# A graph network's row pass and second convolution: bias sum moved to VectorE, squares summed by ScalarE, the sources' second form made where it is used

## The chip, the cores and the metric

One core of one Trainium2 chip. The metric is the device time of one execution in microseconds, median of several runs. TensorE, VectorE (DVE), ScalarE (ACT), GpSimd (POOL) and SyncE (SP) each run their own row of instructions and wait for each other on semaphores; SP and POOL issue most DMA transfers.

## The reference, cut to what matters

Four graph layers run over 100,000 nodes of 128 features with 25,000 edges (source, destination). Each is followed by a residual sum and a layer norm:

```
x = layernorm(x + relu(agg0 + bp + x))                         # attention; agg0 = 0 for a node without edges
x = layernorm(x + relu(rst @ W1 + b1) @ W2 + b2)               # rst = (1 + eps) * x + sum over incoming edges
x = layernorm(x + conv(conv(x)))   # conv(h) = h + relu((sum of weighted neighbours) @ W + b)
x = layernorm(x + elu(agg3 + bias))
```

Only nodes that some edge ends in gather anything. For all others the four layers are a function of the node's own row, and that is how the kernel computes them.

## The kernel before, in words

**The row pass** (`row_pass`, class `RowPass`, lines 660 to 1115) puts every row of x through the four layers as if it had no incoming edge. It works in units of 8 tiles (`UT`): 100 node units of 125 partitions x 8 rows (loaded from `x`, stored to `out`), then 25 source units of 128 x 8 rows, the rows of the edges' source nodes (loaded from `s[0]`), whose forms after the first, second and third layer are stored too (`s[1]`, `s[2]`, `s[3]`), and with them `sh`, the second form plus relu of the first convolution's bias (`conv_c1`). Buffers are double, by the unit's parity.

A unit u passes these steps, each an instruction or a few. GpSimd adds the bias, `rows_u` (line 752). VectorE makes `rows_t` = max(u, 0) + x (770), mean and variance sums (778 to 794). ScalarE takes the root (800), VectorE the inverse (806), ScalarE scales in rows of 128, `rows_x1` (827; 824 in source units). TensorE turns the rows (840), multiplies by the first matrix into `psT` (855) and by the second into `psO` (872, 873), with ScalarE's copies between (849, 861). ScalarE squares `psO` (883, three calls of 384, 384 and 256 columns) and copies two dot products per row (892); VectorE sums the squares, `rows_size` (899); ScalarE's root goes into `rows_mixer` (907). Small steps of 8 numbers a partition on VectorE and two roots on ScalarE follow: 913 to 918, root 932, 938 to 948, root 968, 985 to 994 (988 in source units), which end in the factor `gain`. The mixer is turned by TensorE (955), kept by VectorE (962), multiplied onto `psO` (978), and VectorE writes `rows_out` (1005, three calls).

The order on each engine is written out by hand: turn u of the loop issues steps of units u - 3 to u + 3. On VectorE: mean sums of u + 2 between the second and third steps of u - 2, then the gain and kept mixer of u - 2, the sum of squares of u - 1, first output of u - 2, `rows_t` of u + 3, the other outputs. On SyncE a turn is: store of the first form, load of u + 5 (725), store of u - 2 (731), store of gathered ends (1029), store of the second form (742, 744). On GpSimd: bias sum of u + 3, the second form's sum (761, source units only), then four indirect gathers of 128 rows of x (1059), which wait until the ends gathered two turns before are stored; there are 400, for the edges' sources and destinations, in the first 100 units.

**The two convolutions** (`convolution`, line 1599) run after the edge layer, over 25 pairs of chunks of 512 edges. SyncE loads a chunk of source rows into `src` (1633, four buffers), GpSimd overwrites the rows whose source node has an edge result by gathers from `table` (helper line 508, four a chunk), ScalarE scales by the edge's weight (1689), TensorE turns (1719), VectorE scans along equal destinations (1767), TensorE multiplies (1712), VectorE adds the table's own row (1744), and in the second convolution the residual (1749), mean sums and the norm's factors. A turn t works on pair t as `front`, t - 1 as `back`, t - 2 as `older`, and gathers t + 1 and loads t + 2. The second convolution loads its source rows from `sh`.

Of the kernel before, what the change touches and what calls it, by code (L numbers as in the profile page):

```python
# [27 lines left out]
ALU = mybir.AluOpType  # L28
ACT = mybir.ActivationFunctionType

D = 128
# [8 lines left out]
FOUND_EARLY = 100  # L40
FIRST, LAST, DEGREE = 0, 1, 2
# [26 lines left out]
def gnn_kernel(nc, n_nodes, n_edges, args, out):  # L68
# [15 lines left out]
    k.sh = scratch("sh", (k.slots, D))  # L84
    k.val = scratch("val", (k.slots, D))

    with ExitStack() as ctx:
# [34 lines left out]
        convolution(k, "conv1", k.s[2], k.d[2], None, "L2_gnn_W1", "b_conv1", k.dh)  # L122
        convolution(k, "conv2", k.sh, k.dh, k.d[2], "L2_gnn_W2", "b_conv2", k.d[3])
# [536 lines left out]
class RowPass:  # L660
# [3 lines left out]
              "x1T_kept", "hidden_ready", "hT_ready", "z_ready", "square_ready", "dots_kept", "size_ready", "sdz_ready", "rz_ready",  # L664
              "gap2_ready", "variance2", "sd2_ready", "r2_ready", "mix_ready", "mixT_ready", "mixT_kept", "dot3_ready", "gap3_ready",
              "variance3", "sd3_ready", "r3_ready", "rr_ready", "gain_ready", "full_ready", "out_ready",
              "shift_ready", "x2_ready", "stored_x2", "h1_ready", "stored_h1"]
    PAIRED = ["loaded", "stored_out", "stored_x1", "gathered", "stored_s0", "stored_d0"]

    def __init__(self, k, s, ctx, tag):  # L670
# [6 lines left out]
        def sb(name, shape):  # L677
            return ctx.enter_context(k.nc.sbuf_tensor(f"{tag}_{name}", shape, F32))
        self.x2, self.h1 = sb("x2", [D, UT, D]), sb("h1", [D, UT, D])
# [5 lines left out]
                                                     "dot3", "gap3", "var3", "sd3", "r3", "rr", "gain", "sum", "shift")}  # L685
# [52 lines left out]
    def store_second(self, sp, u):  # L738
        if self.has(u) and self.is_source(u):
            s, v = self.s, u - self.nodes  # L740
            sp.wait_ge(s["x2_ready"], v + 1)
            sp.dma_start(self.rows_of(self.k.s[2], None, u), self.x2[:]).then_inc(s["stored_x2"], 16)
            sp.wait_ge(s["h1_ready"], v + 1)
            sp.dma_start(self.rows_of(self.k.sh, None, u), self.h1[:]).then_inc(s["stored_h1"], 16)

    def add_bias(self, pool, u):
        if self.has(u):
            b, P = u % 2, self.height(u)
            pool.wait_ge(self.s["loaded"][b], 16 * (u // 2 + 1))
            if u > 1:  # L750
                pool.wait_ge(self.s["t_ready"], u - 1)
            pool.tensor_tensor(self.u[0:P, b], self.x[0:P, b], self.k.c["b_p"][0:P, 0:D].unsqueeze(1).to_broadcast([P, UT, D]),  # L752
                               ALU.add).then_inc(self.s["bias_added"], 1)

    def pool_conv(self, pool, u):
        if self.has(u) and self.is_source(u):
            s, v = self.s, u - self.nodes
# [1494 lines left out]
```

## Time and profile before

| | us |
|---|---|
| median of 3 runs (lowest, highest) | 3809.21 (3793.65, 3818.19) |
| the profiled execution | 3802.07 |
| its span, first to last instruction | 3800.3 |
| row pass | up to about 1440 |
| first convolution's gathers | 2532.8 to 2793 |
| second convolution's gathers | 2813.9 to 3086 |

The span is cut by stages with a barrier between, so each stage is read by itself. A row of the profile names the line of the kernel, the engine, the operation, output and inputs, how many, the time and the idle time before it with what ended it. A DMA share is the mean busy share of 16 DMA engines.

### The profile page before, as it was taken

Reading aid. Unit: us, or ns where it says so; the run is one execution under the profiler, and the core shown is the slowest. Engines: PE = TensorE matmul, PEld = TensorE weight load, DVE = VectorE, ACT = ScalarE, POOL = GpSimd, SP = SyncE. Lnnn points to the kernel's source line nnn. Section 1 sums busy time; section 2 is a strip of 40 time slices with the busy share of each in tenths; the row PEclk is TensorE's granted clock in tenths of the full one; section 3 lists DMA queues with packets and bytes.
Section 4 is the critical chain, followed back from the end, with each engine's and each line's share of the span. In section 5 each row is a group of like instructions: output and inputs, shape, how many; then the busy total and the mean of one; then the engine's idle time right before and its main releaser. Section 6 shows DMA issues by size and latency. Waiting matters only on the chain. (4 is left out here: it accounts for less than half of the span.)

```text
span 3800.3 us, 50385 instructions
## 1 busy us (share of the span) xinstructions
PE 2973.1 (78%) x13792; PEld 2097.3 (55%) x13793; DVE 2509.2 (66%) x6721; ACT 1770.8 (47%) x4660; POOL 2108.8 (55%) x1808
## 2 busy tenths in 40 slices
PE   4999999999998896884674567869878869982984
PEld 3666666666666664553453334535545549971552
DVE  5888788888888988998893345543336650028884
ACT  3666666666666660010673334432225533320885
POOL 4666666666664330000786776537767747750676
PEclk9888888888888888997887788875655556765555
DMA  2444455444457774442773223335547655531441
GB/s 89 141 142 143 142 142 143 140 143 142 142 151 226 225 210 135 129 132 73 197 205 83 73 73 108 91 90 161 161 135 202 200 145 157 163 104 41 142 150 63
DMA packets 800947, 525.92 MB, mean 138 GB/s; under 512 B 53672, under 2 KB 758673, under 8 KB 800596
## 3 DMA queue, kind: packets, MB, share of 16 engines
q1 hardware_dynamic: 742294, 460.29, 39.8%
q0 software_dynamic: 51200, 49.58, 6.8%
q10 hardware_dynamic: 7200, 13.14, 1.1%
q8 instruction: 103, 1.69, 0.2%
q14 instruction: 150, 1.23, 0.1%
HBM read 355.40 MB, written 210.09 MB: 149 GB/s over the span
## 5 line engine op out<-in xcount | busy, mean ns | idle before, releaser
L752 POOL TENSOR_TENSOR rows_u<-rows_x,c_b_p 125x1024 f32<-125x1024 f32 (+1 forms) x125 | 295.0, 2360 | 347.9 <-DMA rows_x<-in_x 328.3
L872 PE MATMUL rows_psO<-row_out,rows_x1T 128*125 128x130 f32 (+1 forms) x2000 | 445.9, 310 | 8.1 <-DVE rows_out L1005 7.7
L873 PE MATMUL rows_psO<-hidden_out,rows_hT 128*125 128x130 f32 (+1 forms) x2000 | 440.5, 307 | 0.0
L872 PEld LDWEIGHTS rows_psO<-row_out,rows_x1T 128*125 128x125 f32 (+1 forms) x2000 | 370.6, 224 | 91.1 <-issue 90.2
L873 PEld LDWEIGHTS rows_psO<-hidden_out,rows_hT 128*125 128x125 f32 (+1 forms) x2000 | 356.1, 221 | 0.0
L978 PE MATMUL rows_psO<-mix,rows_mixT 16*125 16x390 f32 (+1 forms) x750 | 283.1, 514 | 87.2 <-DVE rows_mixT L962 86.8
L855 PE MATMUL rows_psT<-rows_x1T,hidden_in 128*128 128x500 f32 (+1 forms) x500 | 301.5, 689 | 8.4 <-ACT rows_x1T L849 8.1
L2179 POOL DMA_INDIRECT out<-b_out,out_ix x200 | 199.5, 998 | 184.8 <-ACT b_out L2168 125.1
L978 PEld LDWEIGHTS rows_psO<-mix,rows_mixT 16*125 16x125 f32 (+1 forms) x750 | 137.4, 195 | 267.1 <-DVE rows_mixT L962 184.7
L508 POOL DMA_INDIRECT l_src<-d,found x200 | 212.2, 1061 | 125.8 <-DMA l_src<-s 68.2
L1712 PEld LDWEIGHTS conv_psA<-c_L_gnn_W,conv_agg 128*128 128x128 f32 x800 | 170.9, 315 | 184.5 <-DVE conv_agg L1767 109.3
L1323 POOL TENSOR_TENSOR b_biased<-b_x,c_b_p 128x512 f32<-128x512 f32 x50 | 62.4, 1274 | 371.8 <-DMA b_x<-d 371.3
L508 POOL DMA_INDIRECT conv_src<-d,found x200 | 199.7, 999 | 107.2 <-issue 57.0
L1689 ACT ACTIVATE conv_weighted<-conv_src,edge_scale 128x128 f32<-128x128 f32 x400 | 126.1, 388 | 282.9 <-DMA conv_src<-d,found 206.4
L1059 POOL DMA_INDIRECT rows_ends<-in_x,dst_ix x200 | 227.7, 1139 | 53.5 <-issue 49.7
L1059 POOL DMA_INDIRECT rows_ends<-in_x,src_ix x200 | 226.2, 1131 | 53.5 <-issue 49.5
L508 POOL DMA_INDIRECT a_src<-d,found x200 | 199.9, 999 | 99.7 <-issue 56.7
L508 POOL DMA_INDIRECT conv_src<-dh,found x200 | 207.0, 1035 | 85.6 <-issue 57.4
L827 ACT ACTIVATE rows_x<-rows_t,rows_r 125x128 f32<-125x128 f32 x800 | 253.0, 389 | 0.3 <-DVE rows_r L806 0.3
L1404 POOL DMA_INDIRECT found<-node_table,src_ix x200 | 213.3, 1066 | 57.3 <-issue 56.2
L849 ACT ACTIVATE rows_x1T<-rows_psT,second_bias 128x500 f32<-128x500 f32 (+1 forms) x250 | 168.0, 672 | 161.0 <-PE rows_psT L840 160.5
L392 PE MATMUL h_ps<-h_hot_w,h_hot_a 128*98 128x512 bf16 x800 | 195.1, 387 | 53.0 <-DVE h_hot_w L346 52.9
(353 smaller groups left out, 7521.0 us busy)
## 6 DMA issues: line engine op xcount, KB each, us to landing
rows_x<-in_x SPq DMA_DIRECT2D x100, 500.0 KB
out<-rows_out SPq DMA_DIRECT2D x100, 500.0 KB
s<-rows_x SPq DMA_DIRECT2D x50, 512.0 KB, 4.7
b_x<-d SPq DMA_DIRECT2D x100, 256.0 KB
h_dst<-in_dst_ext ACTq DMA_DIRECT2D x50, 256.5 KB, 3.8
s<-rows_ends SPq DMA_DIRECT2D x50, 256.0 KB, 3.0
d<-rows_ends SPq DMA_DIRECT2D x50, 256.0 KB, 3.0
rows_x<-s SPq DMA_DIRECT2D x25, 512.0 KB
```

The source lines that it names most:

```text
L392: last = pe.matmul(ps[g][h][0:A, :], hot_a[:, b, g, t], hot_w[:, t % 2, g, h * half:(h + 1) * half], start=False, stop=False, skip_group_c ...
L508: pool.indirect_dma_start(out=rows[:, j, t], out_offset=None, in_=table, in_offset=bass.IndirectOffsetOnAxis(ap=ix[:, at, place:place + 1] ...
L752: pool.tensor_tensor(self.u[0:P, b], self.x[0:P, b], self.k.c["b_p"][0:P, 0:D].unsqueeze(1).to_broadcast([P, UT, D]), ALU.add).then_inc(se ...
L827: last = act.activation(self.x1[0:P, b, t], self.t[0:P, b, t], ACT.Copy, scale=m["r1"][0:P, b, t:t + 1])
L855: pe.matmul(self.psT[b][:, 0:UT // 2 * P], self.k.hidden_in[:], self.x1T[:, b, h, 0:UT // 2 * P], start=True, stop=True).then_inc(s["hidde ...
L872: pe.matmul(self.tile(u, t), self.x1T[:, b, h, at:at + P], self.k.row_out[:], start=(t == lo), stop=False, skip_group_check=True)
L873: last = pe.matmul(self.tile(u, t), self.hT[:, b, h, at:at + P], self.k.hidden_out[:], start=False, stop=(t == hi - 1), skip_group_check=True)
L978: pe.matmul(self.psO[b][n][0:P, 0:(hi - lo) * wide], self.mixT[:, b, 0:P], self.k.mix[:, lo * wide:hi * wide], start=False, stop=True, ski ...
L1059: pool.indirect_dma_start(out=ends[:, b, t], out_offset=None, in_=k.args["x"], in_offset=bass.IndirectOffsetOnAxis(ap=ix[:, n * T + t:n * ...
L1404: return pool.indirect_dma_start(out=k.found[:, n], out_offset=None, in_=k.table, in_offset=bass.IndirectOffsetOnAxis(ap=k.src_ix[:, n:n + ...
L1712: last = pe.matmul(psA[b][:, at], agg[:, j, at], c[weight][:], start=False, stop=(t == T - 1), skip_group_check=True)
L2179: pool.indirect_dma_start(out=k.out, out_offset=bass.IndirectOffsetOnAxis(ap=k.out_ix[:, at:at + 1], axis=0), in_=out[:, j, t], in_offset= ...
```

## The change

In the row pass:

- The bias sum `rows_u` is VectorE's, after the inverse of u + 2 and ahead of the first output of u - 2. GpSimd issues gathers alone.
- ScalarE squares tile by tile, eight calls of 128 columns, each with its sum written to `rows_size`; VectorE's sum of squares is gone, and ScalarE's root follows ScalarE's own last square.
- The gain of a node unit is 1 / (0.5 x mixer x sd3) in place of 2 x rz x r2 / sd3: a product and an inverse for a product, an inverse and a product. In source units one product for two.
- `sh`, its sum on GpSimd and its store are gone; `x2` has two buffers. The count for the mixed tiles is one per group (`full0_ready` to `full2_ready`).

In the convolutions `src` has six buffers and is loaded one pair earlier. The second one loads `s[2]`; VectorE adds `conv_c1` in place (`raised`), and the gathers wait for that instead of the load.

```diff
-    def add_bias(self, pool, u):
+    def dve_bias(self, dve, u):
...
             act.wait_ge(s["z_ready"], 3 * u + n + 1)
-            act.activation(self.square[0:P, b, lo:hi], self.bank(u, n)[:, :, 0:D], ACT.Square).then_inc(s["square_ready"], 1)
+            for t in range(lo, hi):
+                last = act.activation(self.square[0:P, b, t], self.tile(u, t)[:, 0:D], ACT.Square, accum_out=self.small["size"][0:P, b, t:t + 1])
+            last.then_inc(s["square_ready"], 1)
...
-            dve.tensor_reduce(self.small["size"][0:P, b], self.square[0:P, b], mybir.AxisListType.X, ALU.add).then_inc(s["size_ready"], 1)
...
-            dve.tensor_tensor(m["rr"][0:P, b], m["rz"][0:P, b], m["r2"][0:P, b], ALU.mult).then_inc(s["rr_ready"], 1)
...
+                dve.scalar_tensor_tensor(m["spread"][0:P, b], self.mixer[0:P, b, :, 1], 0.5, m["sd3"][0:P, b], ALU.mult, ALU.mult).then_inc(s["spread_ready"], 1)
+                dve.wait_ge(s["spread_ready"], u + 1)
+                dve.reciprocal(m["gain"][0:P, b], m["spread"][0:P, b]).then_inc(s["gain_ready"], 1)
...
             for u in turns_of:
-                rows.add_bias(pool, u + 3)
-                rows.pool_conv(pool, u - 2)
                 gather(u)
...
                 rows.dve_inverse1(dve, u + 2)
-                rows.dve_size(dve, u - 1)
+                rows.dve_bias(dve, u + 3)
                 rows.dve_out(dve, u - 2, 0)
...
+        src = sb("src", [D, SRC_BUFS, T, D])
...
+                if raise_by is None:
+                    pool.wait_ge(s["loaded_s"][j], 16 * src_uses(pair, b))
+                else:
+                    pool.wait_ge(s["raised"], pair.at(b))
...
+            def raised(pair):
+
+                for b in (0, 1):
+                    j = src_buf(pair, b)
+                    dve.wait_ge(s["loaded_s"][j], 16 * src_uses(pair, b))
+                    dve.tensor_tensor(src[:, j], src[:, j], raise_by[:, 0:D].unsqueeze(1).to_broadcast([D, T, D]), ALU.add).then_inc(s["raised"], 1)
...
+                if loading and raise_by is not None:
+                    raised(loading)
```

On VectorE, the end of a node unit's small steps and the wide ones behind it; before:

```order
L794 SCALAR_TENSOR_TENSOR rows_var<-rows_both,rows_gap 125x8
L985 TENSOR_TENSOR rows_rr<-rows_rz,rows_r 125x8
L991 RECIPROCAL rows_r<-rows_sd 125x8
L994 SCALAR_TENSOR_TENSOR rows_gain<-rows_rr,rows_r 125x8
L962 COPY rows_mixT<-rows_psT 16x125
L806 RECIPROCAL rows_r<-rows_sd 125x8
L899 TENSOR_REDUCE rows_size<-rows_square 125x8
L1005 TENSOR_TENSOR rows_out<-rows_psO,rows_gain 125x384
```

And the same place in the changed kernel:

```order
L784 SCALAR_TENSOR_TENSOR rows_var<-rows_both,rows_gap 125x8
L974 SCALAR_TENSOR_TENSOR rows_spread<-rows_mixer,rows_sd 125x8
L976 RECIPROCAL rows_gain<-rows_spread 125x8
L947 COPY rows_mixT<-rows_psT 16x125
L796 RECIPROCAL rows_r<-rows_sd 125x8
L750 TENSOR_TENSOR rows_u<-rows_x,c_b_p 125x1024
L987 TENSOR_TENSOR rows_out<-rows_psO,rows_gain 125x384
```

One small step is gone, and the bias sum of u + 3 stands where the sum of squares of u - 1 stood. On ScalarE, from the second root of a turn to the copy of the turned rows; before:

```order
L968 ACTIVATE rows_sd<-rows_var,elu_bias 125x8
L800 ACTIVATE rows_sd<-rows_var,eps_ln 125x8
L883 ACTIVATE rows_square<-rows_psO 125x256
L883 ACTIVATE rows_square<-rows_psO 125x384
L861 ACTIVATE rows_hT<-rows_psT,first_bias 128x500
```

And in the changed kernel:

```order
L953 ACTIVATE rows_sd<-rows_var,elu_bias 125x8
L790 ACTIVATE rows_sd<-rows_var,eps_ln 125x8
L874 ACTIVATE rows_square,rows_size<-rows_psO 125x128 x5
L851 ACTIVATE rows_hT<-rows_psT,first_bias 128x500
```

Five calls stand ahead of the second relu (`rows_hT`) where two stood, and three ahead of the first where one stood. On VectorE in the second convolution of the changed kernel, the end of one turn and the start of the next:

```order
L1776 BN_AGGR conv_mv<-conv_stats 128x2 x8
L1783 SCALAR_TENSOR_TENSOR conv_agg<-same_dst,conv_agg,conv_psS 128x512 x2
L1739 TENSOR_TENSOR conv_src<-conv_src,conv_c 128x512 x2
L1748 RECIPROCAL conv_r<-conv_sd 128x8
L1750 SCALAR_TENSOR_TENSOR conv_shift<-conv_mv,conv_r 128x8
```

The two sums in place (line 1739, of pair t + 2; `conv_c` is what the row calls `conv_c1`) stand behind the scans of pair t; before, the inverse followed the scans directly.

## Rows read from the trace of the kernel before

**Rows 1.** The page: the span, and two of its DMA issues (KB each).

```profile
span 3800.3 us, 50385 instructions
...
rows_x<-in_x SPq DMA_DIRECT2D x100, 500.0 KB
out<-rows_out SPq DMA_DIRECT2D x100, 500.0 KB
```

**Rows 2.** The last small step of a unit, by source line: duration min/median/max, first and last start.

```profile
L994 DVE SCALAR_TENSOR_TENSOR rows_gain<-rows_rr,rows_r x100: 166/194/2218, 73.6 to 1153.2; 125x8 f32<-125x8 f32 x100
...
L988 DVE TENSOR_SCALAR rows_gain<-rows_rr x25: 171/172/2243, 1163.6 to 1433.3; 128x8 f32<-128x8 f32 x25
```

**Rows 3.** Windows over node and source units: busy by engine, PEclk, DMA share, GB/s.

```profile
60.00:1150.00 1090.00, 1000.59 (x5109) 728.40 (x5109) 891.37 (x2989) 717.02 (x2201) 686.38 (x498) 0.86 0.49 143
...
1153.00:1435.00 282.00, 247.70 (x1223) 178.66 (x1222) 248.57 (x741) 176.75 (x490) 105.35 (x45) 0.85 0.74 220
```

**Rows 4.** Timeline of VectorE in one node unit: start, us, what.

```profile
628.51 1.86 DVE L938 TENSOR_TENSOR rows_dot<-rows_rz,rows_dots 125x8 f32<-125x8 f32 x1 [1.41 <-ACT rows_sd L932]
```

**Rows 5.** Timeline of GpSimd: two bias sums, one gather between them.

```profile
616.87 2.37 POOL L752 TENSOR_TENSOR rows_u<-rows_x,c_b_p 125x1024 f32<-125x1024 f32 x1 [2.25 <-DMA rows_x<-in_x]
...
623.31 1.80 POOL L1059 DMA_INDIRECT rows_ends<-in_x,dst_ix  x1 [0.30 <-issue]
...
628.01 2.35 POOL L752 TENSOR_TENSOR rows_u<-rows_x,c_b_p 125x1024 f32<-125x1024 f32 x1 [2.90 <-DMA rows_x<-in_x]
```

**Rows 6.** Timeline of SyncE's DMA issues: one burst, and a load two bursts later.

```profile
608.08 0.38 SPq L1029 DMA_DIRECT2D d<-rows_ends  x1
608.51 0.39 SPq L725 DMA_DIRECT2D rows_x<-in_x  x1
608.95 0.41 SPq L731 DMA_DIRECT2D out<-rows_out  x1
...
630.40 0.39 SPq L725 DMA_DIRECT2D rows_x<-in_x  x1
```

**Rows 7.** Windows of one microsecond, columns as in rows 3.

```profile
606.00:607.00 1.00, 1.00 (x5) 0.53 (x4) 0.00 (x0) 0.29 (x1) 0.63 (x1) 0.60 0.32 131
...
609.00:610.00 1.00, 1.00 (x8) 0.56 (x6) 0.90 (x8) 0.67 (x3) 0.89 (x1) 1.00 0.89 308
```

**Rows 8.** VectorE's groups, 200 to 1100 us, and one line's durations.

```profile
L938 DVE TENSOR_TENSOR rows_dot<-rows_rz,rows_dots 125x8 f32<-125x8 f32 x81 | 72.7, 897 | 104.6 <-ACT rows_sd L932 104.3
...
L899 DVE TENSOR_REDUCE rows_size<-rows_square 125x8 f32<-125x1024 f32 x82 | 99.3, 1211 | 14.5 <-ACT rows_square L883 13.6
...
L770 DVE SCALAR_TENSOR_TENSOR rows_t<-rows_u,rows_x 125x1024 f32<-125x1024 f32 x82 | 99.8, 1217 | 0.0
...
L938 DVE TENSOR_TENSOR rows_dot<-rows_rz,rows_dots x125: 144/857/2342, 69.8 to 1430.7; 125x8 f32<-125x8 f32 x100, 128x8 f32<-128x8 f32 x25
```

**Rows 9.** Timeline of ScalarE in the same unit.

```profile
626.17 0.49 ACT L883 ACTIVATE rows_square<-rows_psO 125x384 f32<-125x384 f32 x1 [0.56 <-PE rows_psO L873]
...
628.38 1.27 ACT L827 ACTIVATE rows_x<-rows_t,rows_r 125x128 f32<-125x128 f32 x4
...
631.78 0.74 ACT L883 ACTIVATE rows_square<-rows_psO 125x256 f32<-125x256 f32 x2
...
633.81 0.30 ACT L907 ACTIVATE rows_mixer<-rows_size,eps_ln 125x8 f32<-125x8 f32 x1 [0.52 <-DVE rows_size L899]
```

**Rows 10.** VectorE's groups in the source units, 1180 to 1420 us.

```profile
L788 DVE TENSOR_TENSOR rows_sum<-rows_stats 128x8 f32<-128x8 f32 x19 | 23.9, 1260 | 0.0
...
L938 DVE TENSOR_TENSOR rows_dot<-rows_rz,rows_dots 128x8 f32<-128x8 f32 x21 | 23.9, 1140 | 16.9 <-ACT rows_sd L932 16.9
```

**Rows 11.** Gathers of the convolutions and the residual sum, by source line.

```profile
L508 POOL DMA_INDIRECT conv_src<-d,found x200: 994/1000/1009, 2532.8 to 2792.1; - x100
L508 POOL DMA_INDIRECT conv_src<-dh,found x200: 994/1000/1515, 2813.9 to 3084.7; - x100
...
L1749 DVE TENSOR_TENSOR conv_h<-conv_h,conv_res x50: 681/683/734, 2836.6 to 3110.9; 128x512 f32<-128x512 f32 x50
```

More of the change, by code:

```diff
@@ L40 @@
 FOUND_EARLY = 100
+SRC_BUFS = 6
 FIRST, LAST, DEGREE = 0, 1, 2
@@ L1596, in _, with convolution @@
             dve.tensor_tensor(k.edge_scale[:], weight[:], degree[:], ALU.mult)
-def convolution(k, tag, own, table, residual, weight, bias, out):
+def convolution(k, tag, own, raise_by, table, residual, weight, bias, out):
     nc, c = k.nc, k.c
@@ L1623, in convolution, with all_turns, pair, src_buf @@
         block = ctx.enter_context(nc.Block())
+        def all_turns(turn):
+            def pair(t):
+                return Pair(t // 2, t % 2) if 0 <= t < pairs else None
+            for t in range(pairs + 2):
+                turn(*(pair(t + ahead) for ahead in (3, 2, 1, 0, -1, -2)))
+        def src_buf(pair, b):
+            return pair.n(b) % SRC_BUFS
+        def src_uses(pair, b):
+            return pair.n(b) // SRC_BUFS + 1
         def both(pair, buf):
@@ L1659, in _ @@
                 load_dst(Pair(0, 0), b)
-            unrolled_turns(pairs, turn)
+            for b in (0, 1):
+                load_src(Pair(1, 0), b)
+            all_turns(turn)
             for j in range(BUFS):
@@ L1666, in gather, with turn @@
             def gather(pair, b):
[L1667 to L1669 removed]
+                j = src_buf(pair, b)
+                if raise_by is None:
+                    pool.wait_ge(s["loaded_s"][j], 16 * src_uses(pair, b))
+                else:
+                    pool.wait_ge(s["raised"], pair.at(b))
+                for t in range(T):
+                    at = pair.n(b) * T + t
+                    pool.indirect_dma_start(out=src[:, j, t], out_offset=None, in_=table,
+                                            in_offset=bass.IndirectOffsetOnAxis(ap=k.found[:, at, LAST:LAST + 1], axis=0),
+                                            bounds_check=k.slots - 1, oob_is_err=False).then_inc(s["gathered"][j], 16)
+            def turn(early, loading, gathering, front, back, older):
                 for b in (0, 1):
@@ L1674, in _, with turn @@
                 gather(Pair(0, 0), b)
-            unrolled_turns(pairs, turn)
+            all_turns(turn)
         @block.scalar
         def _(act):
-            def turn(loading, gathering, front, back, older):
+            def turn(early, loading, gathering, front, back, older):
                 if older and ends:
@@ L1698, in turn @@
                         last.then_inc(s["out_ready"], 1)
-            unrolled_turns(pairs, turn)
+            all_turns(turn)
         @block.tensor
         def _(pe):
-            def turn(loading, gathering, front, back, older):
+            def turn(early, loading, gathering, front, back, older):
                 for b in (0, 1):
@@ L1720, in turn @@
                         last.then_inc(s["rowsT_ready"], 1)
-            unrolled_turns(pairs, turn)
+            all_turns(turn)
         @block.vector
@@ L1726, in _, with turn @@
             dve.wait_ge(s["start"], 1)
-            def turn(loading, gathering, front, back, older):
+            def raised(pair):
+                for b in (0, 1):
+                    j = src_buf(pair, b)
+                    dve.wait_ge(s["loaded_s"][j], 16 * src_uses(pair, b))
+                    dve.tensor_tensor(src[:, j], src[:, j], raise_by[:, 0:D].unsqueeze(1).to_broadcast([D, T, D]), ALU.add).then_inc(s["raised"], 1)
+            if raise_by is not None:
+                raised(Pair(0, 0))
+                raised(Pair(0, 1))
+            def turn(early, loading, gathering, front, back, older):
                 if older and ends:
```

88 lines of the change are left out of this document (32 added, 56 removed).

## The prediction

> **What bounds the kernel now.** Start with the page's span: 3800.3 us, and 3802.07 us for the profiled execution, so 1.8 us lie around the span; that execution is 0.2% under the median of the runs shown (3809.21). [rows 1]
>
> The change touches the row pass and the two convolutions. The row pass makes its last small step once per unit: 100 node units whose gains run from 73.6 to 1153.2 us, (1153.2 - 73.6) / 99 = 10.90 us each, and 25 source units, (1433.3 - 1163.6) / 24 = 11.24 us each. [rows 2] The first question is what sets 10.90.
>
> Busy shares don't say. Over the node units TensorE is busy 1000.6 of 1090 us, but at a mean granted clock of 0.86, so part of that is the slower level; VectorE 891.4, ScalarE 717.0, that is 8.9 and 7.2 us of each 10.9. [rows 3]
>
> The timeline of VectorE shows a stall that looks like busy time. The product dots x rz on 125x8 takes 1.86 us from 628.51 [rows 4], though the shortest of its 125 takes 0.144 [rows 8]. GpSimd's bias sum runs from 628.01 to 630.36 [rows 5], and VectorE comes free just then. In the groups this line has a mean of 897 ns over 81 calls in the node stretch. [rows 8] The change takes the bias sum off GpSimd, so the stall goes. It is tempting to credit it all: (897 - 150) ns x 100 units is 75 us from this line alone, and with its neighbours about 1.5 us a unit.
>
> But ask who holds the bias sum back. GpSimd starts at 616.87 and 628.01 only after idle time that ended with the load of rows [rows 5], and that load was issued at 608.51 [rows 6]: 8.4 us for 500 KB. SyncE issues the store of the gathered ends, the load and the output store in one burst at 608.08 to 608.95, and next about 11 us later; two bursts later stands 630.40. The loop is: load issued, 8.4 to landing, bias 2.35, four gathers to 625.1 (623.31 + 1.80), 5.3 until they have landed and the next burst's load is issued. That is 21.9 us for two units, 10.95 each: the measured period.
>
> Why 8.4 us for 500 KB? In the windows of one microsecond the DMA share is 0.32 at 131 GB/s when only row loads and output stores run, and 0.89 at 308 GB/s when the 128-row store of the ends runs. [rows 7] 0.32 of 16 engines is five. Load and output store are 2 x 512,000 bytes a unit [rows 1]; at 131 GB/s that is 7.8 us in which five engines work. All DMA work is 0.49 x 10.9 = 5.3 us in units of 16 engines [rows 3]; less 0.32 x 7.8 = 2.5, 2.8 us are left (ends and gathers), and they fall on each of the 16, also on the five. So a row engine has 7.8 + 2.8 = 10.6 of 10.9 us of work. I read the node units as bound by five DMA engines, with the VectorE stall filling time that would else be a wait.
>
> The Trainium skill, DMA: Bandwidth & Descriptors, section on why a DMA increments its semaphore by 16 and not by 1, says that a transfer uses the largest number of engines up to 16 that divides its slowest dimension: 125 rows give five. By that rule the trace agrees (0.32), and no speed on the compute engines helps the node units past this bound.
>
> **The change part by part, node units.** (a) Bias sum: 125x1024 with two SBUF inputs now on VectorE. The nearest row is the line that follows it, same size and inputs, 1217 ns. The sum of squares that goes is 1211 ns. [rows 8] So these cancel; bounds for the new one 1.1 to 1.3. (b) The stall: -1.5 us of VectorE a unit. (c) The gain: one product fewer, -0.16. VectorE's busy time falls from 8.9 to 7.3. (d) ScalarE's squares: before, 0.49 for 384 columns and 0.74 for the other two, 1.1 us a unit. [rows 9] Now eight calls of 125x128, each also writing a sum. The trace has no accumulating call. From below: 0.14 each (as many columns, calls overlapping fully), no change, 1.1. From above: 0.25 for 128 columns plus a small call of its own that overlaps nothing, like the 0.30 of the root in [rows 9], 0.55 each, 4.4. The nearest row is the scaling in rows of 128, four in 1.27, a step of 0.32; with something for the sum I take 0.36, 2.9 us: +1.8 a unit, ScalarE 7.2 + 1.8 = 9.0. The root that follows no longer waits for VectorE's reduction (0.52). [rows 9] (e) The loop through TensorE, relu, root, VectorE's small steps and mix loses the 1.5 and gains about 0.6 from three squares that stand ahead of the relu: 10.9 - 0.9 = 10.0. That is under the DMA's 10.6, so TensorE, VectorE and ScalarE wait for DMA.
>
> What remains to be gained is the DMA's own slack. GpSimd's gathers no longer stand behind a bias sum that waits for a load, so SyncE's queue, which waits for them before each burst, is freed earlier: the ring always has a next transfer. I take 10.55 for 10.90. The floor is 8.7 (7.8 + 0.85 for 262,144 bytes at 308 GB/s, gathers costing the five nothing), but compute then stops it at about 9.8; the top is 10.9. **-0.35 x 100 = -35 us**, bounds 0 and -110. The bias sum now stands in VectorE's row ahead of the outputs and the mean sums: if its load is late, all of these wait at once. Loads are asked for two turns ahead, so this is only the form in which the DMA bound will show.
>
> **Source units.** Here all transfers have 128 rows. GpSimd runs two sums per unit and VectorE is locked twice: 1260 and 1140 ns for two steps of about 150. [rows 10] VectorE 248.6 us of 282, 10.0 us a unit of 11.24 [rows 3]. After: minus 2.1 of stalls, the sum of squares swapped for the bias sum, 7.8. ScalarE 7.1 + 1.8 = 8.9. The store of `sh` goes too (one of five transfers of 512 KB a unit). The loop is 11.24 - 2.1 + 0.5 = 9.6. **-1.6 x 25 = -40 us**, bounds -5 (squares at 0.55) and -55.
>
> **Convolutions.** Both are paced by GpSimd's gathers, 200 each: 259.3 us from first to last in the first, 1.303 each; 270.8 us in the second, 1.361 each, in which single ones reach 1515 ns. [rows 11] The second differs by adds with two SBUF inputs on VectorE (50, 683 ns). They cost (1.361 - 1.303) x 199 = 11.6 us. The change adds 50 adds of the same size: **+12 us**. As a wait it is new too: gather g needs the raised rows, made at the end of VectorE's turn g-2. Behind that gather on GpSimd are only the next gathers. From there to the scan that needs them are two turns, 21.8 us; gathers 10.9 to 11.3, landing 2 to 5, scaling and transposes 3: 16 to 19, so I count no stall; if it shows, 1 us for each of 25 pairs. Bounds 0 and +40. In the first convolution only the loads come earlier, and GpSimd already waits for nothing but its own issue: 0. VectorE's adds lie under TensorE's products.
>
> The Trainium skill, SBUF — State Buffer, section Who interferes with whom, says that a VectorE instruction with two SBUF inputs and a GpSimd instruction that reads SBUF lock each other out for their whole length. For the row pass the trace agrees (1.86 us until 630.36); by the same rule at full price 50 x 0.68 = 34 us would be lost in the second convolution, where the rows so far show a third.
>
> **Sum.** 3802 - 35 - 40 + 12 = **3739 us** (the stages between are as before).
>
> **Rivals.** (1) The stall was the bound and the DMA follows: node units at 9.8, -110 - 40 + 12, 3664. For it: VectorE is held by the lock in most units. Against it: the five engines show 10.6 of 10.9, and the loop closes at 10.95. (2) The DMA has no slack, node units stay 10.90, source units gain only 1.0: -25 + 12, 3789. For it: 10.6 is an estimate. (3) Slower: the accumulating squares. ScalarE has 7.2 busy, about 0.7 of waits that its order forces; from an extra of 3.0 us, 0.51 a call, it sets 10.9. At 0.55 node units take 11.2, +30, source units -5, with the convolution +12: 3839. Place to look: squares, then relu late, then TensorE waiting for ScalarE.
>
> **How the numbers follow.** Forecast 0.50 (own range 3700 to 3780), rival 1 0.13, rival 2 0.24, rival 3 0.13. About 1% is what a measurement of this kernel can tell from no change, 3764 and 3840. Faster: most of the forecast and rival 1, 0.58. Same: rival 2, the forecast's upper end and a mild form of rival 3, 0.32. Slower: the rest of rival 3, with a convolution that stalls, 0.10. The range, 3655 to 3830, takes in rival 1 with its whole gain and most of rival 3, and leaves 2 in 10 out.
>
> **What would show it.** Dots x rz back at about 0.15 us; node period 10.5 with VectorE or ScalarE idle and the bias sum waiting for its load; source period 9.6; a step of 0.36 between squares; gathers of the second convolution 1.42 each. Node units at 10 or less would make the DMA reading wrong; squares at 0.5 or more the ScalarE term.

## The result, and the profile after

The changed kernel takes 3622.61 us (median of 4 runs, 3621.59 to 3633.42), the kernel before 3807.07 beside it (4 runs): ratio 0.9523, 95% interval 0.9487 to 0.9559. The forecast was 3739 us, its range 3655 to 3830: the direction is right, the time lies below the range, and the gain of 63 us that was forecast is a third of the 184 that came. The profiled execution's span is 3621.5 us, 178.8 under the span of before [rows 1].

Where it went is read from the same small steps as [rows 2], the last of a unit, by source line:

```profile
L976 DVE RECIPROCAL rows_gain<-rows_spread x100: 202/203/204, 70.5 to 1012.4; 125x8 f32<-125x8 f32 x100
...
L971 DVE SCALAR_TENSOR_TENSOR rows_gain<-rows_rz,rows_r x25: 157/158/166, 1020.7 to 1251.2; 128x8 f32<-128x8 f32 x25
```

Node units: (1012.4 - 70.5) / 99 = 9.51 us, for 10.90. Source units: (1251.2 - 1020.7) / 24 = 9.60, for 11.24. The whole difference of the spans, in parts: start -3.1, node units 941.9 for 1079.6, -137.7; between the two kinds -2.1; source units 230.5 for 269.7, -39.2; from there to the second convolution's last scan -1.6 (its rows stand below); the rest of the program +4.9. Node units alone are three quarters of the gain, and there the forecast had -35.

The windows over node and source units, columns as in [rows 3]:

```profile
60.00:1010.00 950.00, 910.60 (x5105) 658.29 (x5104) 742.36 (x2892) 783.02 (x3503) 416.79 (x391) 0.94 0.49 164
1018.00:1252.00 234.00, 216.53 (x1196) 154.50 (x1194) 186.84 (x698) 189.40 (x789) 0.00 (x0) 0.95 0.68 202
```

VectorE is busy 742.36 / 950 x 9.51 = 7.4 us a unit (forecast 7.3), ScalarE 7.8 (forecast 9.0), and TensorE's mean granted clock rose from 0.86 to 0.94, its products in line 862 (872 before) taking 292 ns on the page for 310. The DMA share stands at 0.49 as before: if the time that transfers have on record were fixed work, the same work a unit in less time would have raised it. This is the first row that speaks against the forecast's sum.

VectorE's groups from 200 to 950 us. The product dots x rz, which had a mean of 897 ns [rows 8], is at 160; the bias sum on VectorE takes 1161 (1217 was taken):

```profile
L750 DVE TENSOR_TENSOR rows_u<-rows_x,c_b_p 125x1024 f32<-125x1024 f32 x78 | 90.5, 1161 | 0.0
...
L923 DVE TENSOR_TENSOR rows_dot<-rows_rz,rows_dots 125x8 f32<-125x8 f32 x78 | 12.5, 160 | 35.0 <-ACT rows_sd L917 34.7
```

The timeline of ScalarE, answering to [rows 9]: the accumulating squares show as two rows each.

```profile
601.15 0.27 ACT L874 ACTIVATE rows_square<-rows_psO 125x128 f32<-125x128 f32 x1
601.31 0.21 ACT L874 ACTIVATION_READ_ACCUMULATOR rows_square<-rows_psO 125x1 f32 x1
601.40 0.28 ACT L874 ACTIVATE rows_square<-rows_psO 125x128 f32<-125x128 f32 x1
```

The reading of the sum overlaps its own square and the next one; the step from square to square is 0.25 us (0.36 was taken, 0.32 was the nearest row).

GpSimd and SyncE, answering to [rows 5] and [rows 6], in the timeline of the same stretch:

```profile
605.35 1.04 POOL L1040 DMA_INDIRECT rows_ends<-in_x,dst_ix  x1 [4.52 <-DMA d<-rows_ends]
606.36 0.38 SPq L1011 DMA_DIRECT2D d<-rows_ends  x1
606.78 0.58 SPq L725 DMA_DIRECT2D rows_x<-in_x  x1
607.40 1.61 SPq L731 DMA_DIRECT2D out<-rows_out  x1
...
616.01 0.38 SPq L1011 DMA_DIRECT2D d<-rows_ends  x1
616.43 0.56 SPq L725 DMA_DIRECT2D rows_x<-in_x  x1
```

SyncE still issues its three transfers in one burst. But GpSimd waits now for the landing of ends stored two gathers before, no longer for the load. What VectorE waits for, from the table of waits (200 to 950 us: total, times, longest), names a new candidate:

```profile
POOL rows_ends L1040 <- DMA d<-rows_ends: 192.8, 44, 5.3
POOL rows_ends L1040 <- DMA s<-rows_ends: 154.5, 35, 6.2
...
DVE rows_out L987 <- DMA out<-rows_out: 74.1, 57, 2.9
```

In 57 of 79 units the first output waits until the output store two units back has landed and set its buffer free.

### The profile page after: what moved, and what is told of

Its sections match the earlier page's. It is cut to its first block and busy times, and to the rows that moved or that the text cites. A ratio compares the mean times of both kernels' runs of the same rounds, so it can differ in the third digit from the quotient of the medians.

```text
span 3621.5 us, 51612 instructions
## 1 busy us (share of the span) xinstructions
PE 2864.0 (79%) x13792; PEld 2015.1 (56%) x13793; DVE 2332.1 (64%) x6646; ACT 1854.4 (51%) x6285; POOL 1723.7 (48%) x1658
## 5 line engine op out<-in xcount | busy, mean ns | idle before, releaser
L862 PE MATMUL rows_psO<-row_out,rows_x1T 128*125 128x130 f32 (+1 forms) x2000 | 415.7, 292 | 27.2 <-DVE rows_out L987 26.5
L863 PE MATMUL rows_psO<-hidden_out,rows_hT 128*125 128x130 f32 (+1 forms) x2000 | 409.0, 288 | 0.0
L862 PEld LDWEIGHTS rows_psO<-row_out,rows_x1T 128*125 128x125 f32 (+1 forms) x2000 | 333.9, 203 | 101.2 <-issue 99.8
L1040 POOL DMA_INDIRECT rows_ends<-in_x,dst_ix x200 | 211.4, 1057 | 264.5 <-DMA d<-rows_ends 204.7
L863 PEld LDWEIGHTS rows_psO<-hidden_out,rows_hT 128*125 128x125 f32 (+1 forms) x2000 | 323.8, 202 | 0.0
L845 PE MATMUL rows_psT<-rows_x1T,hidden_in 128*128 128x500 f32 (+1 forms) x500 | 277.2, 637 | 26.8 <-ACT rows_x1T L839 26.3
L874 ACT ACTIVATE rows_square<-rows_psO 125x128 f32<-125x128 f32 (+1 forms) x1000 | 260.3, 279 | 53.9 <-PE rows_psO L863 53.6
L963 PE MATMUL rows_psO<-mix,rows_mixT 16*125 16x390 f32 (+1 forms) x750 | 254.7, 471 | 0.7 <-DVE rows_mixT L947 0.7
L987 DVE TENSOR_TENSOR rows_out<-rows_psO,rows_gain 125x384 f32<-125x384 f32 (+1 forms) x375 | 179.8, 506 | 100.9 <-DMA out<-rows_out 80.3
L1718 PE MATMUL conv_psA<-c_L_gnn_W,conv_agg 128*128 128x128 f32 x800 | 200.0, 429 | 48.6 <-DVE conv_agg L1783 48.6
```

The source lines that it names most:

```text
L845: pe.matmul(self.psT[b][:, 0:UT // 2 * P], self.k.hidden_in[:], self.x1T[:, b, h, 0:UT // 2 * P], start=True, stop=True).then_inc(s["hidde ...
L862: pe.matmul(self.tile(u, t), self.x1T[:, b, h, at:at + P], self.k.row_out[:], start=(t == lo), stop=False, skip_group_check=True)
L863: last = pe.matmul(self.tile(u, t), self.hT[:, b, h, at:at + P], self.k.hidden_out[:], start=False, stop=(t == hi - 1), skip_group_check=True)
L874: last = act.activation(self.square[0:P, b, t], self.tile(u, t)[:, 0:D], ACT.Square, accum_out=self.small["size"][0:P, b, t:t + 1])
L963: pe.matmul(self.psO[b][n][0:P, 0:(hi - lo) * wide], self.mixT[:, b, 0:P], self.k.mix[:, lo * wide:hi * wide], start=False, stop=True, ski ...
L1040: pool.indirect_dma_start(out=ends[:, b, t], out_offset=None, in_=k.args["x"], in_offset=bass.IndirectOffsetOnAxis(ap=ix[:, n * T + t:n * ...
```

## The experiments

Two things went away at once with the bias sum on GpSimd, and the forecast had named both. The **stall**: VectorE's small steps held up while that sum runs. The **circle**: load issued, landed after 8.4 us, GpSimd's sum, four gathers, their landing, next load: 21.9 us for two units. The forecast took a third thing for the bound, the **five engines** that carry transfers of 125 rows. The runs below hold one of them and remove the others. All ratios are to the kernel before, measured beside each run. The gap between two units is read in one execution of each kernel.

**1. The two halves of the edit.** `bias_alone` is the kernel before with only the bias sum moved:

```diff
# GpSimd's row
-                rows.add_bias(pool, u + 3)
# VectorE's row
                 rows.dve_inverse1(dve, u + 2)
+                rows.add_bias(dve, u + 3)
                 rows.dve_size(dve, u - 1)
```

> The kernel before with the bias sum alone moved to VectorE, ahead of the sum of squares, which stays there. Both theories lose their cause with it: the lock goes in node units, and GpSimd's gathers no longer wait for loads. VectorE has 8.9 - 1.5 + 1.2 = 8.6 us a unit. Node units 9.8 to 10.1 us if VectorE's row then decides, 9.5 if the five row engines do as in the changed kernel; the whole 80 to 130 us under before. Source units keep one of the two locks: 10.5 to 11 us.

Measured 3655.97 us, ratio 0.9613 (0.9597 to 0.9629), node unit 9.64, source unit 10.18: the node unit lies between the two values expected, and the gain of 145 us beyond the 130. `squares_alone` is the kernel before with only the squares' sum moved:

```diff
# act_square; dve_size goes, and the roots wait for square_ready, sdz_ready
-            act.activation(self.square[0:P, b, lo:hi], self.bank(u, n)[:, :, 0:D], ACT.Square).then_inc(s["square_ready"], 1)
+            for t in range(lo, hi):
+                last = act.activation(self.square[0:P, b, t], self.tile(u, t)[:, 0:D], ACT.Square,
+                                      accum_out=self.small["size"][0:P, b, t:t + 1])
+            last.then_inc(s["square_ready"], 1)
```

> The kernel before with the squares summed by ScalarE's accumulator and VectorE's sum of squares gone; the bias sum stays on GpSimd. Theory A: node units stay at 10.90 us, since neither the loop nor the five engines changed, the whole within 20 us of before (source units may gain 0.5 us each). Theory B: VectorE loses 1.2 us of work, but the stall and the steps behind it stay; node units 10.5 to 10.9.

Measured 3798.18 us, ratio 0.999 (0.9981 to 1.0), node unit 10.92. Theory A. VectorE lost 1.2 us of work a unit and the time stayed: with the stall and the circle in place, the length of VectorE's work was not the bound. The move of one sum is four fifths of the gain. `bias_squares` has both edits, without the new order of the gain and with the source rows' second form still made in the row pass:

> The kernel before with the bias sum on VectorE and the squares summed by ScalarE; the gain's order and the source rows' second form stay as before. Theory A (node units are then at the five engines' pace, as in the changed kernel): node unit 9.5, source unit between bias_alone's 10.18 and the changed kernel's 9.60, 3635 to 3650 us. Theory B (the squares' edit is worth its 1.2 us on VectorE also here): node unit 9.2 or less, under 3620 us.

Measured 3636.34 us, ratio 0.9564 (0.9545 to 0.9582), node unit 9.54, source unit 9.78. Theory A holds.

**2. The five engines.** `split_before` is the kernel before with each node load and store cut in 112 + 13 rows (the waits count both pieces):

```diff
+    def pieces(self, u):
+        return ((0, D),) if self.is_source(u) else ((0, 112), (112, DENSE_P))
...
-            sp.dma_start(self.x[0:self.height(u), u % 2], self.rows_of(k.s[0], k.args["x"], u)).then_inc(s["loaded"][u % 2], 16)
+            for lo, hi in self.pieces(u):
+                sp.dma_start(self.x[lo:hi, u % 2], self.rows_of(k.s[0], k.args["x"], u)[lo:hi]).then_inc(s["loaded"][u % 2], 16)
```

> The kernel before, with each node unit's load and output store cut into 112 and 13 rows. Theory A (the five engines are the slow link of the loop): the DMA share of a quiet microsecond rises well over 0.32, the load lands in 4 us or less where it took 8.4, node units fall to about 10.2 us, the whole by 60 to 100 us. Theory B (lock): the loads land earlier but the stall is still there, node units within 0.2 us of 10.90.

Measured 3794.51 us, ratio 0.9977 (0.995 to 1.0004), node unit 11.03 us. In its timeline the load lands in 4.4 us, half of before:

```profile
632.51 0.77 SPq L732 DMA_DIRECT2D rows_x<-in_x  x2
...
636.89 2.34 POOL L760 TENSOR_TENSOR rows_u<-rows_x,c_b_p 125x1024 f32<-125x1024 f32 x1 [3.54 <-DMA rows_x<-in_x]
```

So the traffic did spread, and the unit did not get shorter: Theory B, and the work of the five engines is not what set 10.90 by itself. This is where the forecast's reading falls. (The ten runs spread from 3770.02 to 3816.95 us and the profiled one took 3806.75, so the 0.1 us between 11.03 and 10.90 says nothing.) But something else now held the load back. SyncE's waits (200 to 950 us) name VectorE, and in VectorE's groups the stall is still there, on the product and on the gain:

```profile
SPq L732 <- DVE rows_t L778: 361.7, 68, 7.3
```

```profile
L1002 DVE SCALAR_TENSOR_TENSOR rows_gain<-rows_rr,rows_r 125x8 f32<-125x8 f32 x68 | 57.0, 838 | 7.1
L946 DVE TENSOR_TENSOR rows_dot<-rows_rz,rows_dots 125x8 f32<-125x8 f32 x69 | 43.6, 631 | 91.1 <-ACT rows_sd L940 90.7
```

In the kernel before, SyncE's waits in the same stretch were for the gathers alone, 69 of them (359.2 + 309.1 us). Here the circle is shorter, and the reading is that compute, slowed by the stall, took its place at almost the same period; the run in 4 bears it out.

**3. The circle without the stall.** `loop_kept` is `bias_alone` with the circle put back in a form that leaves VectorE alone in the node units: GpSimd waits for the load as before, then twice clears a spare tile.

```diff
+    def pool_hold(self, pool, u):
+        if self.has(u):
+            pool.wait_ge(self.s["loaded"][u % 2], 16 * (u // 2 + 1))
+            if u > 1:
+                pool.wait_ge(self.s["t_ready"], u - 1)
+            for n in (2 * u, 2 * u + 1):
+                if n:
+                    pool.wait_ge(self.s["spared"], n)
+                pool.memset(self.spare[:], 0.0).then_inc(self.s["spared"], 1)
```

> The kernel before with the bias sum on VectorE (as in bias_alone, 3656 us, node unit 9.64), and in its place on GpSimd the same two waits (for the rows' load and for the turning two units back) followed by two memsets of a spare 128 x 1024 tile. It keeps GpSimd's order of work, gather ends behind the load's landing, and takes only the two-operand pass away. Theory A (the loop load, bias sum, gathers of ends, their burst, next load sets the period, whoever computes the sum): node unit 10.6 to 11.0 us, 3780 to 3810 us. Theory B (the period came from where the two-operand pass held VectorE's short operations up, and GpSimd's waits for the load were a follower of it): node unit 9.5 to 9.9, 3650 to 3680 us, and the dots times rz stay near their least (140 ns).

Measured 3790.37 us, ratio 0.9952 (0.9932 to 0.9973), node unit (1150.9 - 69.9) / 99 = 10.92. Theory A. In the node units VectorE's small steps are not held up (gain 169 ns, product 161), and the timeline shows the circle:

```profile
L1005 DVE SCALAR_TENSOR_TENSOR rows_gain<-rows_rr,rows_r 125x8 f32<-125x8 f32 x68 | 11.5, 169 | 7.1
```

```profile
606.68 0.39 SPq L726 DMA_DIRECT2D rows_x<-in_x  x1
...
615.32 1.96 POOL L764 MEMSET rows_spare<- 128x1024 f32 x2 [5.23 <-DMA rows_x<-in_x]
...
617.44 1.01 POOL L1070 DMA_INDIRECT rows_ends<-in_x,dst_ix  x1 [0.15 <-issue]
...
621.38 1.22 POOL L1070 DMA_INDIRECT rows_ends<-in_x,dst_ix  x1 [0.30 <-issue]
...
627.71 0.39 SPq L726 DMA_DIRECT2D rows_x<-in_x  x1
```

Load issued 606.68, landed by 615.32, gathers from 617.44 to 622.60, and the load two units on 5.1 us later at 627.71: 21.0 us. This is a short one: the mean over the node units is 2 x 10.92 = 21.8. That the circle is closed all along, and not only here, the waits show (200 to 950 us). Each of 69 bursts waits for gathers, and each of 69 holds on GpSimd for a load:

```profile
SPq L1040 <- DMA rows_ends<-in_x,src_ix: 353.7, 37, 12.4
SPq L1040 <- DMA rows_ends<-in_x,dst_ix: 308.9, 32, 11.7
...
POOL rows_spare L764 <- DMA rows_x<-in_x: 222.8, 69, 7.4
```

The stall of the node units is gone and their period with the circle stands where it stood (10.92 for 10.90), although GpSimd's hold is 0.4 us shorter. Of the 15 us less of the whole run 13 lie in the source units, (1417.9 - 1161.4) / 24 = 10.69 us for 11.24. There VectorE is held up in this run too, by the second sum that GpSimd still makes and also by the clearings: a source unit's gain is a `tensor_scalar`, and it ends when the clearing beside it ends.

```profile
1194.14 1.97 POOL L764 MEMSET rows_spare<- 128x1024 f32 x2
1195.11 1.02 DVE L999 TENSOR_SCALAR rows_gain<-rows_rr 128x8 f32<-128x8 f32 x1
...
L999 DVE TENSOR_SCALAR rows_gain<-rows_rr x25: 171/1011/1021, 1161.4 to 1417.9; 128x8 f32<-128x8 f32 x25
```

**4. Neither.** `split_loop_kept` is `loop_kept` with the transfers cut as in `split_before`.

> loop_kept (3790 us, node unit 10.9, no held-up short operation on VectorE) with the node rows' loads and stores cut in 112 + 13 rows. In loop_kept and in the kernel before, a circle takes two units: load issued, landed 8.4 us later, GpSimd's pass 2.0 to 2.4, four gathers 5.3, their burst's landing some 4.9, then the next load is issued. Theory A (that circle was the period, and the landing of the load is its longest part): the load lands in about 4 us, the circle takes some 17 us for two units, and VectorE or TensorE take over at 9.0 to 9.7 us a unit: 3580 to 3670 us. Theory B (GpSimd's wait for the load follows something else): node unit stays at 10.6 to 11.0, 3770 to 3800 us.

Measured 3665.47 us, ratio 0.9625 (0.9603 to 0.9647), node unit (1018.7 - 67.3) / 99 = 9.61. Theory A. With it the square is complete, node units in us:

| | full circle | circle shortened or cut |
|---|---|---|
| stall | 10.90 (before) | 11.03 (`split_before`) |
| no stall | 10.92 (`loop_kept`) | 9.61 (`split_loop_kept`), 9.64 (`bias_alone`) |

Two bounds of the same height. In this square taking either away alone gives the node units nothing; taking both away gives 1.3 us each. The small steps say the same: against `split_loop_kept`, `split_before` has the product at 631 ns for 156 and the gain at 838 for 168, 1.15 us a unit in these two alone, and its unit is 1.4 us longer. The stall's height hangs on where it falls, as the next run shows.

The cut of the transfers both shortens the circle and takes the load off the five engines, so the lower two runs don't tell these apart. `bias_alone` does, and so does `ends_later` below: they keep the transfers of 125 rows whole and run at 9.64 and 9.94. The work of the five engines fits in 9.64 us; what they gave the kernel before is the 8.4 us of landing, the longest link of the circle.

**5. The circle cut in another way.** `ends_later` is the kernel before with one word changed in SyncE's row, so that the wait for the gathers stands a unit later, behind the next load.

```diff
-                store_ends(u + 1)
+                store_ends(u)
```

> The kernel before, with the gathered ends stored one turn later in SyncE's row, so that the load and the output store of a turn no longer stand behind the gathers of the same turn. GpSimd's bias sum and its lock on VectorE stay. Theory A (the loop load, bias sum, gathers, burst through SyncE's queue sets the node unit): the loop has one turn more, node units fall from 10.90 to 10.0 to 10.4 us, the whole by 50 to 90 us. Theory B (the lock's stall on VectorE sets the node unit, transfers only follow): node units stay within 0.1 us of 10.90, the whole within 15 us.

Measured 3712.61 us, ratio 0.9771 (0.9754 to 0.9788), node unit (1057.3 - 73.0) / 99 = 9.94, a little under what Theory A gave; source units stay at 11.16. So the circle can be taken away alone with a gain, if the stall moves with it. The stall did not go, it moved: in VectorE's groups the product is at 273 ns, and the long pass of the rows at 1695 where it was 1217.

```profile
L770 DVE SCALAR_TENSOR_TENSOR rows_t<-rows_u,rows_x 125x1024 f32<-125x1024 f32 x75 | 127.1, 1695 | 0.0
...
L938 DVE TENSOR_TENSOR rows_dot<-rows_rz,rows_dots 125x8 f32<-125x8 f32 x76 | 20.8, 273 | 13.2 <-ACT rows_sd L932 13.2
```

With the circle cut, GpSimd's sum runs elsewhere in VectorE's row. On the long pass it costs 0.3 us a unit (9.94 for 9.64 of `bias_alone`, if all of it is laid to the stall, though `bias_alone` has 1.2 us more of work on VectorE), on the product and the gain it held the unit at 11.03. That the place makes this difference is read from these two runs; no run moved the sum alone by a chosen distance.

**6. What bounds the changed kernel.** `split_after` is the changed kernel with transfers of 112 + 13 rows.

> The changed kernel with each node unit's load and store cut in a 112-row and a 13-row transfer, which before the change spread the traffic from five DMA engines over all, at no gain. Theory A (now that the stalls are gone, the five engines that carry the rows set the unit's 9.51 us, seen in VectorE's 76 us of waits for stores): those waits go, node unit 9.0 to 9.3 us, 3570 to 3600 us, ratio 0.98 to 0.99 of the changed kernel's 3623. Theory B (compute's own round of hand-overs sets 9.5): node unit 9.45 to 9.55, 3615 to 3630 us.

Measured 3575.77 us, ratio 0.9381 (0.9358 to 0.9405), node unit (958.2 - 68.2) / 99 = 8.99. The time and the unit are Theory A's: the wait of the outputs for their store is gone from the table of waits, and what the five engines carry did hold the changed kernel at 9.51. The window over its node units shows what comes next, TensorE busy 871 of 890 us:

```profile
60.00:950.00 890.00, 870.97 (x5051) 631.08 (x5051) 738.06 (x2876) 767.10 (x3478) 430.60 (x388) 0.98 0.58 173
```

Whether they held it by their work or again by a landing is not parted. For the work speaks that an output store issued at 597.06 in the changed kernel releases VectorE only at 613.59, 16.5 us later and more than a unit. But a second circle closes here too. Each of 79 bursts waits for the gathers (200 to 950 us), and all 79 of GpSimd's waits for ends, shown above, are for a store:

```profile
613.59 0.56 DVE L987 TENSOR_TENSOR rows_out<-rows_psO,rows_gain 125x384 f32<-125x384 f32 x1 [1.94 <-DMA out<-rows_out]
...
615.10 1.06 POOL L1040 DMA_INDIRECT rows_ends<-in_x,dst_ix  x1 [4.77 <-DMA d<-rows_ends]
...
624.93 0.38 SPq L1011 DMA_DIRECT2D d<-rows_ends  x1
```

```profile
SPq L1011 <- DMA rows_ends<-in_x,dst_ix: 318.1, 45, 9.4
SPq L1011 <- DMA rows_ends<-in_x,src_ix: 240.9, 34, 9.0
```

Ends stored at 606.36, landed by 615.10, gathers, next store from the same buffer at 624.93: 18.6 us, of 19.0 for two units. The store of the ends lands in 8.6 us here (median of the `d` stores), in 3.0 in the kernel before and in 5.1 in `split_after`, so the cut of the transfers loosens this circle as well.

`split_bias` is the same cut on `bias_alone`, to see what the squares' edit is worth when the engines don't cap it.

> The kernel before with the bias sum on VectorE and the transfers cut in 112 + 13 rows; the squares' sum stays a reduction on VectorE. With split_after (node unit 8.99) it shows what the squares' edit is worth once neither the circle nor the five engines bind. Theory A (VectorE's reduction of 1.2 us is then on the path): node unit 9.5 to 9.7, 3635 to 3665 us. Theory B (VectorE has room, TensorE sets the unit at 9.0): node unit 9.0 to 9.2, 3590 to 3610 us.

Measured 3650.69 us, ratio 0.9599 (0.9583 to 0.9615), node unit (1016.0 - 67.7) / 99 = 9.58. Theory A: without the other edits VectorE's reduction is on the path: 9.58 against 8.99, 0.6 us a unit, of which the five engines let the changed kernel keep 0.1 (9.64 to 9.51). The two differ in the gain's order as well, so the 0.6 is for both edits.

`after_ends_later` and `split_after_ends` put the edit of 5 on the changed kernel and on `split_after`.

> The changed kernel with the store of the gathered ends one unit later in SyncE's row, the edit that alone took the kernel before from 3801 to 3713 us. Theory A (its gain was only that the two-operand pass fell elsewhere; that pass is gone): no gain, 3610 to 3635 us. Theory B (SyncE's row makes the load late in both): node unit 9.51 to 9.1 or less, about 3580 us.

> The changed kernel with transfers cut in 112 + 13 rows (split_after, 3576 us, node unit 8.99) and the ends' store one unit later in SyncE's row. TensorE is busy 871 of 890 us in split_after's node units. Theory A (TensorE sets the unit): no change, 3570 to 3585 us. Theory B (SyncE's waits for the gathers still make loads late): node unit 8.8 or less, under 3560 us.

Measured 3633.65 us, ratio 0.9548 (0.9529 to 0.9568), node unit 9.56; and 3571.52, ratio 0.9385 (0.9369 to 0.9401), node unit 9.00. No gain in either, as Theory A of each had it. Where GpSimd no longer waits for the load, that circle is not there to be cut; the circle of the ends is not cut by this edit, and SyncE still waits for gathers 78 times in `after_ends_later`. So the run doesn't show Theory A's reason, only its time. `split_after` and `split_after_ends` beat both kernels, and can't be told apart.

**7. The sums of the second convolution.** `no_raise` is the changed kernel with `None` for `k.conv_c1` in the call of the second convolution, so that its source rows lack that constant.

> The changed kernel without the sums that raise the gathered first form to the second one in the second convolution (50 of 681 ns on VectorE); it leaves out that constant, so the second convolution's source rows are another form. Theory A (the sums cost what was forecast): its gathers go from 1.404 back to 1.36 us each or below, 8 to 12 us less in all, some 3612 us. Theory B (VectorE's sums hide behind GpSimd's gathers, and the longer period comes from the other table that they read): within 3 us of 3623.

Measured 3624.71 us, ratio 0.9526 (0.95 to 0.9552). The gathers, by source line after and in `no_raise`:

```profile
L1671 POOL DMA_INDIRECT conv_src<-dh,found x200: 991/997/1444, 2629.3 to 2908.7; - x100
```

```profile
L1671 POOL DMA_INDIRECT conv_src<-dh,found x200: 995/1000/1432, 2631.8 to 2898.3; - x100
```

1.404 us each, and 1.339 without the sums: 12.9 us shorter, and nothing of it in the time. Neither theory had this: A is right about the gathers, B about the total. The consumer explains it. The stage's first clearing and last scan, before, after and in `no_raise`:

```profile
L1767 DVE TENSOR_TENSOR_SCAN conv_agg<-same_dst,conv_agg,conv_psS x100: 1246/1280/1281, 2541.7 to 3103.6; 128x512 f32<-128x512 bf16 x100
L1725 DVE MEMSET conv_agg<- x2: 59/59/59, 2529.1 to 2809.1; 128x1 f32 x2
```

```profile
L1783 DVE TENSOR_TENSOR_SCAN conv_agg<-same_dst,conv_agg,conv_psS x100: 1245/1279/1281, 2356.6 to 2919.9; 128x512 f32<-128x512 bf16 x100
L1731 DVE MEMSET conv_agg<- x2: 59/59/59, 2344.1 to 2623.7; 128x1 f32 x2
```

```profile
L1783 DVE TENSOR_TENSOR_SCAN conv_agg<-same_dst,conv_agg,conv_psS x100: 1246/1279/1281, 2358.3 to 2922.0; 128x512 f32<-128x512 bf16 x100
L1731 DVE MEMSET conv_agg<- x2: 59/59/59, 2345.7 to 2626.4; 128x1 f32 x2
```

294.5, 296.2 and 295.6 us: with gathers 12.9 us shorter the stage is 0.6 us shorter, so it is paced by what stands behind the gathers, with more than 10 us of room in them. Which engine of the consumer sets it was not tried.

## Why the prediction was wrong, and where it was right

**What bounds the kernel (the step that failed).** The prediction found the circle, closed it at 10.95 us and then asked why the load takes 8.4 us. There it went from a time to a work: 7.8 us of row transfers plus 2.8 us of ends and gathers, 10.6 of 10.9 us on each row engine, hence "bound by five DMA engines" and 10.55 after. The sum does not hold: `bias_alone`, with the same transfers, runs at 9.64. In the table of DMA queues (200 to 950 us) the gathers' queue, before and after, reads

```profile
q0 software_dynamic: 8712, 17.86, 14.3%
```

```profile
q0 software_dynamic: 9997, 20.49, 10.5%
```

That is 0.143 x 16 x 750 / 8712 = 197 ns a packet before and 126 ns after, for packets of the same size. The time on record for a packet stretches with what runs beside it; it isn't work that must be paid in every order. The same stands in the windows: a DMA share of 0.49 is 5.3 us of 16 engines in a unit of 10.90, and 4.7 in one of 9.51, for the same bytes. Whether the 7.8 or the 2.8 was the more wrong, no run tells. What the five engines need was no more than 9.5 us a unit. How little a busy share says of a bound, windows of half a microsecond from 600 to 660 us show: the DMA share never falls under 0.28 in the changed kernel and in `bias_alone` (five of 16 are 0.31), and yet `bias_alone` gains only 0.06 us a unit when its transfers are spread (`split_bias`).

What the runs showed in its place: the circle, closed by the 8.4 us of landing, and the stall, each good for 10.9 to 11.0 us. The change takes away both. The prediction had written the circle down and did not carry it on: with GpSimd's wait for the load gone, the circle of 21.9 us is open. The term: -35 us taken, -137.7 measured, beyond its own bound of -110, which rested on 9.8 for compute, a value for which it shows no row (its own sum of the round gave 10.0); compute alone does 9.0.

**The Trainium skill** on DMA: Bandwidth & Descriptors, section Why a DMA increments its semaphore by 16 and not by 1, was cited for 125 rows on five engines. The runs agree with the rule (a DMA share of 0.32, and a load of 112 + 13 rows lands in 4.4 us for 8.4). What the prediction drew from it, that a faster compute engine can't help the node units, doesn't follow, and `bias_alone` refutes it.

**The stall as filler.** Half right. `loop_kept` shows that removing it alone gives the node units nothing beside the circle, as was said. `split_before` against `split_loop_kept` shows that it was a bound of its own at 11.0, and not only time that would else be a wait.

**Rival 1** (the stall was the bound, 9.8, 3664 us) came nearest in the number and had half of the mechanism: without the circle's going too, it would have given nothing. **Rival 2** (no slack, 3789) rested on the same wrong bound as the forecast. **Rival 3** fell with the squares at 0.25 us, half of the 0.51 from which it decides.

**Compute terms.** Bias sum 1.16 us for the bounds 1.1 to 1.3: right. VectorE 7.4 for 7.3: right. Squares 0.25 for 0.36, inside 0.14 to 0.55, and ScalarE 7.8 for 9.0: too high. Compute's own round was taken at 10.0 and is 9.0 (`split_after`): the granted clock is 0.86 before and 0.98 there, which the estimate took as fixed; how much of the miss this is was not measured.

**Source units.** 9.6 forecast, 9.60 measured, -39.2 for -40 us. The number is right, but its parts are not, and that they add up is luck. The forecast took 2.1 off for the two locks and put 0.5 on for the squares. Added one after the other, the runs give 1.06 off for the bias sum (11.24 to 10.18), 0.40 off for the squares' edit (to 9.78) and 0.18 off for all the rest, `sh` and its lock among it (to 9.60). The squares gained where a cost was put, and the stalls were worth little more than half of their length. In another order of the edits the parts could differ; no run tried it.

**Convolutions.** The slower gathers are there (1.404 us for the 1.42 forecast), the term is not: +12 us taken for the second stage, 1.7 measured. The step that failed is that both stages "are paced by GpSimd's gathers"; the second is not, its gathers have room. The page SBUF — State Buffer, section Who interferes with whom, of the Trainium skill was weighed with a full price of 34 us; the gathers were 12.9 us longer with the adds than without, the program nothing that can be measured.

## What to carry to other kernels

When a circle through in-order queues closes at the measured period, don't replace it by a throughput bound made from packet times: ask which of its links the change cuts, and take the links' own latencies. Look for a second bound of the same height before crediting or dismissing the first; a two-by-two of runs, each cause kept and removed, tells them apart where single removals read "no change". After the change look for the next circle by the same waits: here one through the ends' stores closed at nearly the new period. A stage whose feeder grew slower loses nothing until the feeder is later than its consumer: compare the consumer's first and last step, not the feeder's.

## What the runs showed of the hardware

- An accumulating square on ScalarE, 125x128 from PSUM, is on record as 278 ns and a reading of the sum of 211 ns, but they overlap, and a row of them steps at 0.25 us, under the 0.32 of a scaling of the same size.
- What GpSimd and VectorE run together decides whether VectorE is held up. Beside GpSimd's sum of two inputs (2352 ns) the 125x8 gain reached 2218 ns. Beside two clearings of 128x1024 (952 ns each, `loop_kept`, node units) VectorE's small steps stayed at their length and its own bias sum at 1.16 us. Beside the same clearings a 128x8 `tensor_scalar` (source units) took 1011 ns for 171 and ended with the clearing.
- The time of a transfer hangs on what stands beside it: a 256 KB store of 128 rows lands in 3.0 us in the kernel before, in 8.6 in the changed one and in 5.1 with the row transfers cut in 112 + 13.
- The granted clock of TensorE over node units went 0.86, 0.94, 0.98 as its waits went (busy 0.92, 0.96, 0.98 of the window): the gain of a wait removed and that of the clock came together, and no run here parts them.
